# Last graph layer on sorted edge tiles with one gathered row an edge, and two wide products a group that nobody reads

## The edit

- Bucketing: the quads lie in another order in memory, so that a partition's quads are contiguous; VectorE works out the place with three more small operations. The zeros are written behind the loads of the edges.
- `unpack` (by target) writes two contiguous arrays, `by_target` (node, local node), instead of slots.
- New `order_tiles` (by source) takes the place of `unpack`: within each tile of 128 slots it sorts the slots by local node, and writes five arrays: other node, local node, a mark at the first slot of each node in the tile, a mark at the last, the edge's number.
- The GAT loops and e1 load the two arrays with one contiguous read.
- e1 also projects the edges' rows in their own order: 403 chunks of 512 edges; the products are stored as `kv_rows`, 264 f32 an edge (128 key, 8 x (16 value + a one)).
- e3 gathers one row of `kv_rows` for each slot, 4 gathers a group, with 8 groups in flight. The maximum of a node is found on the sorted tiles: for two groups at once, 8 tiles x 9 columns are turned, one scan along the slots keeps a running maximum that starts anew at each node, the result is turned back, what isn't at a node's last slot is set to zero, and a one-hot product brings it to the node. The loop's pass has 8 groups. The one-hot is made by ScalarE. In each group TensorE makes two products of 512 bf16 columns into `idle_ps`, which nobody reads.

The core of the diff, for e3 and e1:

```diff
+def pairs_loop(engine, body):
+    for r in range(RU):
+        body(r, r, r // 2, True, False)
+    with engine.Fori(1, NG // RU - 1) as i:
+        for r in range(RU):
+            body(i * RU + r, r, i * (RU // 2) + r // 2, False, False)
...
 def attention_edges
@@ tensor
+                def ask(k, r):
+                    b = pe.value_load(group_block[0:1, bass.ds(k, 1)], min_val=0, max_val=NB - 1)
+                    pe.wait_ge(s_hot_t, k + 1)
+                    if not (isinstance(k, int) and k == 0):
+                        pe.wait_ge(s_prod, k)
...
+                def turn_scores(b, k, r):
+                    pe.wait_ge(s_score, k + 2)
+                    pe.wait_ge(s_ends, b + 1)
+                    pe.wait_ge(s_best, b + 2)
+                    pe.transpose(turn_ps[:, 0:P], score[:, r:r + 2, :, :].rearrange("p a j m -> p (a j m)"), const["ident"][:, :])
+                    pe.transpose(turn_ps[:, P:2 * P], ends[:, r // 2, 0, :, :].rearrange("p t m -> p (t m)"),
+                                 const["ident"][:, :]).then_inc(s_turn, 1)
+                def to_nodes(b, k, r):
+                    pe.wait_ge(s_final, b + 2)
+                    pe.wait_ge(s_gmax, b + 1)
+                    for t in range(T):
+                        mm = pe.matmul(node_ps[:, t * M:(t + 1) * M], hot[:, r + t // G, t % G, :], final[:, r // 2 % 2, t, :],
...
+                def stream():
+                    pe.matmul(idle_ps[:, :], const["next_h"][:, :], const["zeros"][:, 0:256].bitcast(BF16), start=True, stop=True)
+                def group(k, r, pair, first, last):
+                    ahead, more = not (last and r + 4 >= RU), not (last and r + 2 >= RU)
+                    stream()
+                    if ahead:
+                        turn_hot(k + 4, (r + 4) % RU)
+                    if r % 2 == 0 and more:
+                        turn_scores(pair + 1, k + 2, (r + 2) % RU)
+                    if ahead:
+                        ask(k + 4, (r + 4) % RU)
+                    if r % 2 == 0 and more:
+                        turn_back(pair + 1, (r + 2) % RU)
+                    stream()
+                    add_up(k, r)
+                    if r % 2 == 0 and more:
+                        to_nodes(pair + 1, k + 2, (r + 2) % RU)
+                    if r % 2 == 1 and more:
+                        for n in range(2):
+                            look_up(k + (1 + n), (r + 1 + n) % RU)
@@ scalar
+                def group(k, r, pair, first, last):
+                    if not last:
+                        index(k + RU, r)
+                    if not (last and r + 4 >= RU):
+                        act.wait_ge(s_look, k + 1)
+                        turned_hot(k + 4, (r + 4) % RU)
+                    if r % 2 == 0 and not (last and r + 2 >= RU):
+                        turned_copy(pair + 1, (r + 2) % RU)
+                    act.wait_ge(s_z, k + 1)
+                    nc.scalar.activation(w[:, :, :], z[:, :, :], ACT.Exp).then_inc(s_w, 1)
...
+                        one_hot(k + 5, (r + 5) % RU)
@@ vector
+                    logits(k, r)
...
+                        add(k - 1, (r - 1) % RU, blocks[r - 1] if r else block_of(k - 1))
+                    if r % 2 == 0 and more:
+                        running_maximum(pair + 1, (r + 2) % RU)
...
+                    if r % 2 == 1 and more:
+                        group_maximum(pair + 1, (r + 1) % RU)
+                    messages(k, r)
+                    if ahead:
+                        products(k + 4, (r + 4) % RU)
+                    if r % 2 == 0 and more:
+                        final_values(pair + 1, (r + 2) % RU)
+                    if r % 2 == 1 and more:
+                        for n in range(2):
+                            blocks[r + 1 + n] = block_of(k + (1 + n))
+                            new_shift(k + (1 + n), (r + 1 + n) % RU, blocks[r + 1 + n], pair + 1)
+                    if ahead:
+                        scores(k + 4, (r + 4) % RU)
...
 def sum_edges
@@ sync
+                def load(c, r, tail):
+                    if not (isinstance(c, int) and c < 2):
+                        sp.wait_ge(s_turn, c * 2 - 2)
+                    for t, a in ((0, keys), (1, values)):
+                        sp.dma_start(raw[:, r % 2, t, :, :], a[chunk_rows(c, tail), :].rearrange("(p j) d -> p j d", j=G)
+                                     ).then_inc(s_raw[r % 2], 16)
+                def store(c, r, tail):
+                    sp.wait_ge(s_taken, c * 2 + 2)
...
+                with sp.Fori(1, KVP - 1) as i:
+                    for r in range(U):
+                        load(i * U + r + 1, (r + 1) % U, False)
+                        store(i * U + r, r, False)
@@ tensor
+                def group(k, r, first, last, chunk, tail):
+                    if chunk:
+                        turn(chunk_of(k, r, last), r)
+                    add_up(k, r, first)
+                    if chunk:
+                        project(chunk_of(k, r, last), r)
```

Of `order_tiles`, a step of 8 tiles: ScalarE copies their keys (`copy_key`), TensorE spreads them (`turn`, 8 transposes), VectorE compares four tiles and ScalarE the other four with sums along the row, VectorE makes the ranks and from them one-hot moves of 8 x 128 columns in bf16, TensorE moves the slots' words (`move`), ScalarE copies them back (`take`):

```diff
+                    for t in range(BYV):
+                        mm = nc.vector.tensor_scalar(junk_v[:, h, t, :], key_ps[:, h, t // 4, (t % 4) * P:(t % 4 + 1) * P],
+                                                     key_r[:, h, t:t + 1], 0.0, ALU.is_lt, ALU.add, accum_out=less[:, h, t:t + 1])
...
+                    for t in range(BYV, T):
+                        mm = nc.scalar.activation(junk_a[:, h, t, :], key_ps[:, h, t // 4, (t % 4) * P:(t % 4 + 1) * P], ACT.Sign,
+                                                  scale=-1.0, bias=key_r[:, h, t:t + 1], accum_out=less[:, h, t:t + 1])
...
+                with dve.Fori(0, HALF) as i:
+                    for h in range(2):
+                        rank_tiles(i, h)
+                        make_moves(i, h)
```

More of the change, by code:

```diff
@@ L38 @@
 SLOTQ = SLOTS // QS
-DUMP = P * PQ
+NT = NG * G
+NGX = NG + NS * PQ
 FAR = 1.0e30
@@ L1198, in _, with turn @@
+                for r in range(U):
+                    index(r, r)
+                chunks_loop(act, group)
             @block.tensor
             def _(pe):
-                def add_up(k, r, first, last):
+                def turn(c, r):
+                    for t in range(2):
+                        if t == 0:
+                            pe.wait_ge(s_raw[r % 2], (c - r) * (32 // 2) + (r // 2 + 1) * 32)
+                        if not (isinstance(c, int) and c == 0):
+                            pe.wait_ge(s_turned, c * 2 + (t - 1))
+                        for j in range(G):
+                            mm = pe.transpose(turn_ps[:, t, j * P:(j + 1) * P], raw[:, r % 2, t, j, :], const["ident"][:, :])
+                        mm.then_inc(s_turn, 1)
@@ L1201, in add_up @@
+                def add_up(k, r, first):
                     pe.wait_ge(s_rows[r], (k - r) * (16 * G // U) + 16 * G)
@@ L1641, in add_up @@
                     for j in range(G):
-                        mm = pe.matmul(sum_ps, hot[:, r, j, :], msg[:, j * H3:(j + 1) * H3, :].rearrange("p h c -> p (h c)"),
-                                       start=(j == 0), stop=(j == G - 1))
+                        mm = pe.matmul(sum_ps[:, :], hot[:, r, j, :], rows[:, r, j, D:KVW], start=(j == 0), stop=(j == G - 1))
                     mm.then_inc(s_sum, 1)
-                def group(k, r, first, last):
-                    near, r1 = not (last and r + 1 >= U), (r + 1) % U
-                    later, r2 = not (last and r + 2 >= U), (r + 2) % U
-                    between = {0: key_rows, 1: turn, 2: value_rows, 3: project_keys, 5: ask}
-                    for h in range(H3):
-                        if near:
-                            spread(k + 1, r1, h)
-                        if later and h in between:
-                            between[h](k + 2, r2)
-                        if h == 4:
-                            add_up(k, r)
-                    if later:
-                        project_values(k + 2, r2)
-                    if near:
-                        look_up(k + 1, r1)
@@ L1670, in _ @@
+                for r in range(4):
+                    turn_hot(r, r)
+                    ask(r, r)
+                turn_scores(0, 0, 0)
+                turn_back(0, 0)
+                to_nodes(0, 0, 0)
+                for r in range(2):
+                    look_up(r, r)
+                pairs_loop(pe, group)
             @block.vector
             def _(dve):
-                st = Steps(dve, s_step)
-                nc.vector.memset(value[:, :, :, HC3], 1.0).then_inc(s_ones, 1)
-                dve.wait_ge(s_ones, 1)
@@ L1777, in _ @@
-                for r in range(3):
-                    one_hot(r, r)
-                query_copy(0, 0)
-                query_copy(1, 1)
-                products(0, 0)
-                scores(0, 0)
-                for h in range(H3):
-                    maximum(0, 0, h)
-                new_shift(0, 0, block_of(0), lambda: products(1, 1), lambda: scores(1, 1))
-                query_copy(2, 2)
-                groups_loop(dve, group)
```

(3 more changed lines are left out.)

762 lines of the change are left out of this document (486 added, 276 removed).

## What the kernel has to compute

```python
# layer 0: two GAT convolutions (forward and with src and dst exchanged), 4 heads
e = leaky_relu(e_src[src] + e_dst[dst], 0.2); ex = exp(e - segment_max(e, dst)[dst])
out = segment_sum(h[src] * (ex / segment_sum(ex, dst)[dst]), dst) + b
# layer 1: total - segment_sum(h[src], dst), normed, then one product with W
# layer 2: a third GAT convolution
# layer 3: attention over edges, 8 heads of 16; here dst = src of the graph
q = h @ Wq.T + bq
k = edge_attr_128 @ Wk.T + bk          # one row an edge
v = edge_attr_128_n2 @ Wv.T + bv
score = sum(q[dst] * k, per head) / 4
ex = exp(score - segment_max(score, dst)[dst])
out = segment_sum(v * ex / segment_sum(ex, dst)[dst], dst) @ Wo.T + bo
```

## Baseline

| | us |
|---|---|
| median of 3 runs | 20370.99 (20363.73 to 20375.41) |
| the profiled execution | 20359.46 |
| its span | 20357.4 |

### One profiled run, no edit

One profiled execution on the slowest core, in us unless ns is written; L12 is line 12 of the kernel. 1 busy time (PEld: TensorE's weight loads), 2 busy tenths in 40 slices (PEclk: granted clock), 3 DMA queues, 4 the chain that ended last, 5 costly groups with the idle time before them and its releaser, 6 DMA issues. The chain is left out here.

```text
span 20357.4 us, 371770 instructions
## 1 busy us (share of the span) xinstructions
PE 13251.8 (65%) x97628; PEld 12595.4 (62%) x97628; DVE 14339.8 (70%) x44653; ACT 6840.7 (34%) x18828; POOL 12042.8 (59%) x11989
## 2 busy tenths in 40 slices
PE   0202257777778888444444777775888888888887
PEld 0101147777667777433333777774888888888887
DVE  8979948888869999411112888885777777777775
ACT  0000125555546666100000555552333333333332
POOL 2625636666557777477771666663655565555553
PEclk8656668999879999655555898996888898898887
DMA  0000032212432222511114211114111111111114
GB/s 7 1 19 2 2 57 48 48 49 49 41 51 51 52 51 51 48 51 51 51 51 28 50 48 47 47 47 30 42 41 41 41 41 41 41 41 41 41 41 33
DMA packets 498339, 820.53 MB, mean 40 GB/s; under 512 B 281806, under 2 KB 316964, under 8 KB 497188
## 3 DMA queue, kind: packets, MB, share of 16 engines
q0 software_dynamic: 382976, 756.79, 18.1%
q1 hardware_dynamic: 114724, 58.22, 2.1%
HBM read 782.78 MB, written 31.46 MB: 40 GB/s over the span
## 5 line engine op out<-in xcount | busy, mean ns | idle before, releaser
L1706 DVE CUSTOM_DVE_ANT_0 e_junk<-e_spread_ps,e_far 128x512 bf16<-128x512 f32 x3712 | 2523.2, 690 | 1129.5 <-PE e_spread_ps L1628 991.8
L1504 POOL DMA_INDIRECT e_krow<-in_edge_attr,e_idx x1856 | 1803.3, 972 | 2072.4 <-PE e_row_ps L1593 1317.3
L635 POOL DMA_INDIRECT e_rows<-table,e_idx x1856 | 1842.4, 993 | 1300.0 <-issue 568.2
L1628 PE MATMUL e_spread_ps<-ident,e_score 128*128 128x128 f32 x14848 | 2498.1, 302 | 38.6 <-DVE e_gmax L1706 38.4
L635 POOL DMA_INDIRECT e0f_rows<-table,e0f_idx x1856 | 1823.9, 983 | 1140.4 <-issue 576.8
L635 POOL DMA_INDIRECT e0b_rows<-table,e0b_idx x1856 | 1849.1, 996 | 887.2 <-issue 546.2
L1181 POOL DMA_INDIRECT e_rows<-h_rows,e_idx x1856 | 1807.1, 974 | 759.8 <-issue 483.7
L1504 POOL DMA_INDIRECT e_vrow<-in_edge_attr_n,e_idx x1856 | 1752.4, 944 | 565.6 <-issue 497.0
L1628 PEld LDWEIGHTS e_spread_ps<-ident,e_score 128*128 128x128 f32 x14848 | 2012.2, 158 | 68.7 <-DVE e_gmax L1706 68.6
L1206 PE MATMUL e_sum_ps<-e_rows,e_hot 128*128 128x128 f32 x3712 | 958.0, 440 | 1507.2 <-DMA e_rows<-h_rows,e_idx 1492.3
L1206 PEld LDWEIGHTS e_sum_ps<-e_rows,e_hot 128*128 128x128 f32 x3712 | 826.3, 328 | 1638.8 <-issue 1518.7
(11 more groups left out here) (488 smaller groups left out, 36313.2 us busy)
## 6 DMA issues: line engine op xcount, KB each, us to landing
e0f_rows<-table,e0f_idx POOLq DMA_INDIRECT x1856
e0b_rows<-table,e0b_idx POOLq DMA_INDIRECT x1856
e_rows<-h_rows,e_idx POOLq DMA_INDIRECT x1856
e_rows<-table,e_idx POOLq DMA_INDIRECT x1856
e_krow<-in_edge_attr,e_idx POOLq DMA_INDIRECT x1856
e_vrow<-in_edge_attr_n,e_idx POOLq DMA_INDIRECT x1856
target_quads<-t_send,t_to POOLq DMA_INDIRECT x416
source_quads<-s_send,s_to POOLq DMA_INDIRECT x416
```

What stands on the lines that cost most here:

```text
L635: nc.gpsimd.indirect_dma_start(rows[:, r, j, :], None, table[:, :], bass.IndirectOffsetOnAxis(ap=idx[:, r, j:j + 1], axis=0)).then_inc(s_r ...
L1504: nc.gpsimd.indirect_dma_start(ring[:, r % 2, j, :], None, t[:, :], bass.IndirectOffsetOnAxis(ap=idx[:, r, j:j + 1], axis=0)).then_inc(s[r ...
L1628: mm = pe.transpose(spread_ps[:, h % 2, j * P:(j + 1) * P], score[:, r % 2, j, h:h + 1].to_broadcast([P, P]), const["ident"][:, :])
L1706: nc.vector.tensor_tensor_reduce(junk[:, h % 2, :], spread_ps[:, h % 2, :], far[:, r % 2, :], 1.0, -2 * FAR, ALU.add, ALU.max, gmax[:, h:h ...
```

## Timing with the edit

Change in run time: -7.1%.

The median went from 20367.8 to **18929.3 us** (18901.9 to 18958.6, 4 runs): ratio 0.929, 95% interval 0.928 to 0.931. The profiled execution has a span of 18956.9 us, 1400.5 less than before.

The account below looks back on a forecast made before the run. The prediction started from the edge loop e3, 6033.8 us, 30% of the span. Terms -3190 + 650 + 275 + 80 + 15 = -2170 from a median of 20371 gave 18,200 us; 17,550 to 18,950 held 8 in 10.

Parts of the forecast that it names:

- e1: Projections moved into stage e1: 403 chunks at 6.0 us, decided by SP's loop of loads and stores; +275 us, 0 to +850.
- e2: Stage e2, 2887.3 us before: its wait for slots becomes one contiguous read; predicted difference -37 us.
- e3's clock: In e3, TensorE's longest wait falls from 1.82 to some 0.7 us, so full clock was taken; e3 3190 us less.
- The first rival: TensorE's clock not held in e3: +210 us at a mean of 0.90, 18,410; 20,200 all at half clock; chance 0.2.
- e3's chain: In e3, the dependent steps from one pair's first shift look-up to the next pair's: 11.8 us at full clock, 5.9 a group.
- That rival: In e3, one gather of 1056 bytes costs GpSimd as much as two of 512: 10.2 us a group, 20,100; chance 0.03.
- Of the wide products the two ahead of a hot turn lengthen it, 0.5 us a pair; the other two fill waits: In e3, of four wide products a pair, two add 0.5 us to the chain and two cost nothing.
- e3's loop and the fetch: e3's longer loop, at even odds: nothing, or some 3 us in 56 passes for instruction fetches, 0.15 a group on the mean.
- e0b joins the fetched loops: e0b's VectorE loop moves in the program and is fetched anew each pass: +190 us.
- The slots: In e0f, e0b and e2, the 44.8 us wait for slots becomes one contiguous read of about 8: -110 us.
- The sort: order_tiles: 232 steps at 2.7 us, by TensorE's half clock; +650 us, from +440 to +1000.
- the rival with few engines: e1's transfers run on few engines and the kernel is slower: 31,600 us on one engine; chance 0.04.

Follow-up runs that it names:

- run 4: Changed kernel with twelve wide products a pair in e3, ahead of query and shift look-ups, in place of its four: 18331 us, e3 2989.
- run 9: Changed kernel with 15, 60, 14 and 108 one-column memsets ahead of VectorE's loops in e0f, e0b, e2 and e3: e0f 2875 us, e0b 2579, e2 2607, e3 4024.
- runs 8: Changed kernel with 21, 48, 9 and 5 one-column memsets ahead of VectorE's loops in e0f, e0b, e2 and e3: 18210 us.
- run 10: Changed kernel with four row buffers in e1 in place of two, loads of chunk c+3 issued ahead of the store of c: 18777 us, e1 2437.5.

## Looking back

### Why the prediction was right or wrong

The forecast of a gain of 2170 us came out at 1400, in the stages of the table. e3 missed by 786, the sort, e0f and e0b by some 50 each; e1 and e2 came out 115 and 56 below their forecasts, which is why the total is not further off: luck, not a better account of e3.

- **e3's clock** is the step that failed: "TensorE's longest wait is then some 0.7 us, the hot's copy, where e3 now shows 1.82 at the look-up; I take the full clock." The waits came nearly so, at most 0.8 us for the copy and 0.9 for the new shift from 16000 to 17000 us; the clock was 0.78. From shorter waits I inferred a kept clock, and did not ask what kind of products stand between the waits. The prediction's own sign, "if e3's clock is 0.9 or less", says the same. The first rival named the outcome; its price, at a mean of 0.90, was 210 us. By its own sum, 9 us of TensorE a pair, 0.78 would be some 590 us, an estimate; twelve wide products gave back 641 of the 786. The busy share does not tell it: in one row e1 has 0.90 at 74% busy, in another e3 has 0.75 at 92%. The Trainium skill, TensorE: Matmul & The Clock Gate, Part 1: The HAM clock gate, says that the clock follows how busy the array has been of late. The runs agree only if "busy" is not the profile's busy time.
- **e3's chain** at full clock, 11.8 us a pair, was near: 12.7 with eight wide products more (run 4), and 11.2 in another order. The lists of work a group were right too: GpSimd is not the bound (it waits 329 us in 1000 for the sums), and its gather of 1056 bytes takes 1.00 us, e1's of 512 0.97. That rival was nil.
- **"Of the wide products the two ahead of a hot turn lengthen it, 0.5 us a pair; the other two fill waits"**: the other two stood ahead of the sums, where the trace shows no wait; TensorE's waits were at the query and shift look-ups. 0.5 us a pair was my price for the four, 0.92 the measured one, at a lower clock.
- **e3's loop and the fetch**: of my even odds it got the good side, no instruction packet from 15400 to 18750 us; the price of the other side, 3 us in 56 passes or 168 us, was under-sized: 394 (run 9).
- **e0b joins the fetched loops**: right, and by the stated sign, packets and a stand at the first logits. +205 against +153. The Trainium skill, Runtime: NRT & Kernel Launch, Instruction fetch mechanics, says that a taken branch to a target outside the two pages held, each of 256 instructions, waits for a fetch. The runs agree on the wait; they differ on the size: three blocks of 128 fit all places of runs 8 and 9, two of 256 do not.
- **The slots**: -110 in three stages, -37 each. e2 lost 93 and e0f gained 23, so the change in what the fetches cost is as large as this term. e0b shows it free of that, not fetched before the change and not with the loops shifted: 2600.7 to 2563.2, 37.5 less.
- **The sort**: +650 forecast; 709 up to e0f, less 11 for the bucketing, 698. From 2700 to 3200 us there are 169 steps, 2.96 us each against 2.7; VectorE and ScalarE wait for TensorE's spread (100 and 143 us in those 500), at a clock of 0.61. The reason was right, the step 9% short.
- **e1**: +275 forecast, +160. The loop through SP, store and load was the one that decides (run 10); its length was 5.7 us a chunk (352 gathers in 500 us, four a chunk), the prediction's own figure for full clock, and not the 6.0 that I took; the clock was 0.90. The transfers ran at 234 GB/s over the engines at a share of 0.73, so the rival with few engines was nil.

### What to carry to other kernels

Read the granted clock by stretches of a few us beside TensorE's order before trusting a busy share: here, products of few columns with short waits among them kept it busy and lost the clock. Filler helped only at those places; the same four products cost 214 us in one place and gained 196 in another. Count the instructions of a loop's pass on its engine, look for instruction packets in the stage, and move the loop by a few cheap instructions: 83 one-column memsets gave 719 us here (18929 to 18210).

### What the runs showed of the hardware that I had not expected

- A loop of 368 instructions on VectorE costs 211 to 249 us more in some 2800 when it lies badly, and every edit ahead of it in VectorE's stream can turn that on or off in all later loops. A comparison of two kernels can be off by several hundred us for this alone.
- In the order in which TensorE was busy 92% of the time, with waits of 0.3 to 0.5 us, its clock was 0.75, lower than in the change's order, where it was busy 85% at 0.78.
